# Four fused layers on eight cores: another order of weight splits and loads, and a pooled layer whose last keys are summed in fp16 parts

## The chip, the cores and the metric

The kernel runs on the 8 cores of one Trainium2 chip. Each core takes 8 of the 64 batch rows and works alone; all cores read the same weights. The metric is device time in microseconds of the slowest core. A core has TensorE (PE; its weight loads are PEld), VectorE (DVE), ScalarE (ACT), GpSimd (POOL) and SyncE (SP), which here only issues DMAs. Each runs its own instructions in the order written and meets the others at semaphores alone.

## The reference

`x` is [64, 32, 256], `cond_2048` is [64, 256]. Four layers follow one another, each added to its input:

```python
# 1: transformer block, adaLN conditioned
ada = (cond @ ada_w + ada_b)[:, None]
shift1, scale1, gate1, shift2, scale2, gate2 = split(ada, 6)
qkv = (ln(x) * (1 + scale1) + shift1) @ qkv_w + qkv_b      # 16 heads of 128
y = x + gate1 * (softmax(q @ k.T * 128**-0.5) @ v @ out_w + out_b)
y = y + gate2 * (gelu((ln(y) * (1 + scale2) + shift2) @ ffn_w1 + b1) @ ffn_w2 + b2)
x = x + y
# 2: GRU over the 32 steps, first state cond
x = x + scan(gru_cell, cond, x)
# 3: attention over 8 blocks of 4 steps, query cond
blk = x.reshape(B, 8, 4, H).sum(2);  keys = blk @ Wk.T
keys = keys / rms(keys) * rms_weight
pooled = sum(softmax(keys . cond) * blk) @ Wo.T            # one vector for all steps
x = x + layernorm(x + pooled) * ln_gamma + ln_beta
# 4: 32 Runge-Kutta steps, each four times tanh(q) @ coupling.T, driven by x[:, t]
x = x + rk4(cond, cond, x, coupling, bias)
```

## The kernel before

Features lie on the 128 partitions in KC = 2 chunks; tokens (256 a core) lie along the free axis. There is no loop on the chip: Python writes every instruction out, for each engine in its own function (`sp`, `pe`, `act`, `dve`, `pool`), and the order of the text is the order on the engine. What an instruction needs from others is a `wait_ge(semaphore, count)` in front of it.

*Layer 1.* fp32 products are made of rounded parts: a weight W is W_hi (rounded by ScalarE) plus W_lo = W − W_hi, and a product is three matmuls (`three`, L410). Attention goes over NU = 4 units `u` of four heads (loop from L548). A unit takes 768 KB of `qkv_w` for each of the two chunks (`load_unit`, L355) and 512 KB of `out_w` (`load_wo`, L366). The raw weights have two slots, so unit 2's load waits until unit 0's parts are made. W_hi is ScalarE's (`weights_high`, `weights_high1`), W_lo of chunk 0 is VectorE's (`weights_low`), W_lo of chunk 1 is GpSimd's (L1573), which also splits `out_w` (`split`, L1513), both FFN weights, `w_ih` and the coupling matrix (`J_h`, L1570 and L1576). TensorE's order in a unit is: query and key of head 0 (`project_qk(u, 0)`), in units from 1 on one pair of adaLN tiles (`ada_tiles`, L425; `ADA_UNIT` says which: GATE1 in unit 1, SCALE2 in 2, SHIFT2 in 3), then further projections, `scores`, and, one unit behind, `attend` and `head_sum`. The tiles of unit 1 wait for `ld_ada2` (L559), the second DMA of `ada_w`: 1 MB that SyncE issues after `load_wo(1)` and before the four late weights (`hh`, `wk`, `wo`, `cp`), `load_wo(2)` and `load_unit(3)`. GpSimd's instructions before unit 2's W_lo wait for all four late weights (`ld_late`, L1569), as `J_h` is made there. `keep_busy(n)` (L523) issues n matmuls on zeros into an unused bank. In the second norm, TensorE sums `x_all`, issues idle matmuls, and sums the squares (`sq`).

*Layer 2.* The GRU loop runs over `t` in 32 steps; between gate products TensorE does side work (`beside`, L713): the late inputs' products, means, and from step 20 on the fp32 products of finished blocks with `wo_c` and `wk_sb` (`block_product`, L707). State and weights go in as fp16 high and low parts (`hp`, `hh_b`). Each step: VectorE scans `hp` (event "h1"), the new state ("h") and the low part ("h2"); GpSimd adds the state to the row of `xtb` and sums blocks of four rows (`blk`, `blk_part`). The last step leaves "h1" as a scan out, for nothing there needs the parts.

*Layer 3*, from L1354 on VectorE and L778 on TensorE. VectorE completes block 7 (`blk`), TensorE makes the last two blocks' keys in fp32, then the sums of squares and the scores, then the last three blocks' projections, then the mean of the last 8 rows. Softmax and pooling give `awo` (L1387). `yt` holds the centred rows; `awo` is added in two parts (`PARTS`: rows 0 to 7, rows 8 to 31). ScalarE squares each, TensorE sums it over features (`variances`, two matmul pairs, one for each part), and ScalarE takes `Ln` and `Exp` for the reciprocal root (`frs`), both parts, before it loads the table with tanh (L1023). VectorE then makes the drive `Dr` of rows 0 to 7.

*Layer 4.* Per step four tanh evaluations; VectorE makes each tanh's fp16 low part (`low_part`, L1415), TensorE multiplies with `J_h`. What is left of layer 3 for rows 8 to 31 runs beside the first steps (`rest`).

Of the kernel before, what the change touches and what calls it, by code (L numbers as in the profile page):

```python
# [22 lines left out]
NU = 4  # L23
# [113 lines left out]
LAST_STATE = gru_at(T - 1, "h1")  # L137


def build(nc, xT, small, cond, ada_w, qkv_w, out_w, ffn_w1, ffn_w2, w_ih, w_hh, wk, wo, coup, out):  # L140
# [16 lines left out]
    with ctx:  # L157
# [48 lines left out]
        (hp, gi_b, l_end) = row(  # L206
            l_end, ("hp", [P, 2, CB, 3], F16), ("gi_b", [P, 2, T, 2, CB], F16))
# [20 lines left out]
        ADA_BANK = {SCALE1: OB[1], SHIFT1: OB[0], GATE1: SB, SCALE2: SB, SHIFT2: SB, GATE2: OB[0]}  # L228
        ADA_UNIT = {1: GATE1, 2: SCALE2, 3: SHIFT2}
# [124 lines left out]
        def _(sp):  # L354
# [21 lines left out]
            sp.dma_start(ada_sb[:, :, 0:first], ada_w[:, :, 0:first]).then_inc(ld_ada, 16)  # L376
# [1371 lines left out]
```

## Time and profile before

| | us |
|---|---|
| median of 3 runs (lowest, highest) | 310.26 (309.45, 311.25) |
| the profiled execution, of which all rows are | 309.13 |
| its span (slowest of 8 cores, core 1) | 307.4 |
| busy: PE, PEld | 240.3, 215.1 |
| busy: DVE, ACT, POOL | 224.2, 117.5, 133.6 |
| chain that ended last, by engine | DVE 45%, PE 38%, DMA 6%, issue 5%, ACT 3% |
| largest pieces of the chain | PE L415 13%, PE L693 8%, DVE L1423 6%, DMA of `ada_w` 6% |

Spans of the cores lie between 305.7 and 307.4 us. Times in rows are microseconds from the start of the span. A row of a timeline gives start, length, engine, line, operation, output and inputs, count, and in brackets how long the engine had been idle before it and whose work ended that. A row with a count above 1 covers several instructions. The granted clock is 1.00 where TensorE runs at 2.4 GHz and 0.50 at 1.2 GHz. L415 is inside `three`, so it stands for most fp32 products.

### The profile page before, as it was taken

The page shows a single profiled execution, that of the slowest core. Times are in us where ns is not written, and L with a number is a line of the kernel's source. Part 1 is how long each engine was busy: PE and PEld are TensorE (multiplying, and loading weights), DVE is VectorE, ACT ScalarE, POOL GpSimd, SP SyncE. Part 2 cuts the span into 40 slices and gives each one's busy share as a digit, 9 for nine tenths or more (in the row PEclk, how much of TensorE's full clock was granted, in tenths as well). Part 3 has the DMA queues.
Part 4 walks back from the last instruction along what each step waited for, and adds up shares of the span by engine and source line. Part 5 has one row for each costly group of instructions (what it writes and reads, how often), then busy time and mean ns, then how long its engine had stood idle before and what let it go on. Part 6 is the DMA issues. An engine that isn't in the chain of part 4 may idle for free.

```text
span 307.4 us, 11362 instructions; the slowest of 8 cores (305.7 to 307.4 us)
## 1 busy us (share of the span) xinstructions
PE 240.3 (78%) x4357; PEld 215.1 (70%) x4357; DVE 224.2 (73%) x1328; ACT 117.5 (38%) x540; POOL 133.6 (43%) x338
## 2 busy tenths in 40 slices
PE   7893999999999989988998866566666666666664
PEld 6983889898889978878987755455555555555553
DVE  3744367756655566655555469999999999999997
ACT  2662254434216545433335154432333333333331
POOL 3669479959502313232223016533333333333331
PEclk9798599999999995555555555555555555555555
DMA  6999982400000000000000000000000000000000
GB/s 133 305 310 308 337 293 84 158 3 2 0 2 0 2 3 3 2 4 3 2 4 4 0 0 3 3 3 11 3 3 3 11 3 3 3 11 3 3 3 11
DMA packets 5158, 15.72 MB, mean 51 GB/s; under 512 B 1008, under 2 KB 1392, under 8 KB 4976
## 3 DMA queue, kind: packets, MB, share of 16 engines
q1 hardware_dynamic: 5104, 15.00, 15.4%
q8 instruction: 34, 0.56, 0.7%
q14 instruction: 20, 0.16, 0.2%
HBM read 14.74 MB, written 0.26 MB: 49 GB/s over the span
## 4 chain that ended last, share of the span: by engine, by line
DVE 45%; PE 38%; DMA 6%; issue 5%; ACT 3%; POOL 1%; SPq 1%; DVEq 0%; ACTq 0%
PE ps L415 13%; PE ps L693 8%; DVE ps L1423 6%; DMA ada_sb<-ada_w 6%; DVE ps L1428 5%; DVE cubed L1437 4%; DVE th_h L1417 4%; DVE cubic L1433 4%; PE ps L703 2%; PE ps L710 2%; PE ps L507 2%; PE ps L661 2%; PE ps L428 2%; DVE s_p L1478 2%; DVE s_p L1466 2%
## 5 line engine op out<-in xcount | busy, mean ns | idle before, releaser
L811 PE MATMUL ps<-th_h,J_h 128*128 128x8 f16 x2048 | 77.7, 170 | 48.1 <-ACT th_h L1045 47.5
L811 PEld LDWEIGHTS ps<-th_h,J_h 128*128 128x128 f16 x2048 | 66.6, 105 | 59.4 <-ACT th_h L1045 58.3
L1045 ACT ACTIVATE th_h<-ps 128x16 f16<-128x16 f32 x127 | 23.4, 184 | 82.4 <-DVE ps L1423 82.3
L1437 DVE TENSOR_TENSOR_SCAN cubed<-cubic 128x64 f32<-128x64 f32 x128 | 36.3, 284 | 0.0
L693 PE MATMUL ps<-hp,hh_b 128*128 128x8 f16 x768 | 32.9, 170 | 1.6 <-DVE hp L1333 1.4
L1655 POOL TENSOR_TENSOR V__146<-Pp,Kt 128x64 f32<-128x64 f32 x32 | 10.2, 318 | 49.6 <-DVE Pp L1492 49.6
L693 PEld LDWEIGHTS ps<-hp,hh_b 128*128 128x128 f16 x768 | 27.7, 104 | 4.9 <-DVE hp L1333 1.8
L1423 DVE SCALAR_TENSOR_TENSOR ps<-ps,cubed 128x16 f32<-128x16 f32 x127 | 23.4, 185 | 1.1
L1625 POOL TENSOR_TENSOR xtb<-xtb,terms__116 128x16 f32<-128x16 f32 x32 | 7.3, 228 | 38.1 <-DVE terms__116 L1336 38.0
L1428 DVE SCALAR_TENSOR_TENSOR ps<-ps,cubed 128x16 f32<-128x16 f32 x127 | 23.5, 185 | 0.1
L1417 DVE TENSOR_TENSOR th_h<-ps,th_h 128x16 f16<-128x16 f32 x127 | 21.9, 172 | 1.0 <-ACT ps L1047 1.0
L1047 ACT ACTIVATE ps<-ps 128x16 f32<-128x16 f32 x127 | 21.4, 168 | 0.1
L1325 DVE TENSOR_TENSOR_SCAN ps<-chain,ps 128x48 f32<-128x48 f32 x32 | 8.4, 262 | 16.3 <-ACT chain L980 15.3
L1433 DVE SCALAR_TENSOR_TENSOR cubic<-ps,cubed 128x48 f32<-128x48 f32 x96 | 20.1, 209 | 0.0
L415 PE MATMUL ps<-x_hi,W_hi 128*128 128x256 f32 x60 | 19.2, 319 | 0.1
L415 PE MATMUL ps<-x_hi,W_lo 128*128 128x256 f32 x60 | 17.8, 297 | 0.0
L415 PE MATMUL ps<-x_lo,W_hi 128*128 128x256 f32 x60 | 17.7, 295 | 0.0
L526 PE MATMUL ps<-idle 128*128 128x128 bf16 x205 | 15.4, 241 | 1.0 <-DVE idle L1057 1.0
L703 PE MATMUL ps<-hp,hh_b 128*128 128x8 f16 (+1 forms) x256 | 15.9, 180 | 0.0
L1101 DVE TENSOR_SCALAR qk<-ps,vec 128x256 f32<-128x256 f32 x16 | 7.7, 483 | 11.0 <-PE ps L415 10.1
L980 ACT ACTIVATE chain<-ps 128x16 f32<-128x16 f32 x32 | 6.2, 193 | 24.9 <-PE ps L693 24.7
L870 ACT ACTIVATE qk<-ps,vec 128x256 f32<-128x256 f32 x16 | 7.6, 474 | 20.7 <-PE ps L415 19.8
(238 smaller groups left out, 686.4 us busy)
## 6 DMA issues: line engine op xcount, KB each, us to landing
raw<-qkv_w SPq DMA_DIRECT2D x6, 768.0 KB, 11.3
raw_wo<-out_w SPq DMA_DIRECT2D x4, 512.0 KB, 10.8
raw<-qkv_w SPq DMA_DIRECT2D x3, 512.0 KB, 8.1
ada_sb<-ada_w SPq DMA_DIRECT2D x1, 1024.0 KB, 13.1
f_raw<-ffn_w SPq DMA_DIRECT2D x2, 512.0 KB, 8.9
f_raw<-ffn_w SPq DMA_DIRECT2D x1, 1024.0 KB, 6.0
hh<-w_hh SPq DMA_DIRECT2D x1, 768.0 KB, 13.7
ih_raw<-w_ih SPq DMA_DIRECT2D x1, 768.0 KB, 4.8
```

Of the source, the lines that this page charges most:

```text
L415: r = pe.matmul(out_, lhsT, rhs, start=first and i == 0, stop=last and i == n - 1, skip_group_check=skip)
L526: pe.matmul(ps[:, IDLE_BANK, 0:P], idle[:, :], idle[:, :], start=True, stop=True)
L693: r = pe.matmul(gate_sum(gate, t)[:, c, :], hh_b[:, w_, k, ms], hp[:, part, k * B:k * B + B, 2], start=False, stop=part == 1 and k == KC - ...
L703: r = pe.matmul(state_sums(t)[:, 0:n, c * B:c * B + B], hh_b[:, w_, k, ms], hp[:, 0:n, k * B:k * B + B, 2], start=False, stop=w_ == 0 and ...
L811: return pe.matmul(to[:, c * B:c * B + B], J_h[:, w_, kk, c * P:c * P + P], th_h[:, k % 2, part, kk * B:kk * B + B], start=first, stop=las ...
L1045: act.activation(th_h[:, k % 2, 0, :], before, ACT.Tanh).then_inc(rk_act, 1)
L1047: act.activation(th_ps, point, ACT.Tanh).then_inc(rk_act, 1)
L1417: inc(TT(th_h[:, k % 2, 1, :], th_ps if t or k > 1 else th[:, :], th_h[:, k % 2, 0, :], Su))
L1423: inc(STT(before, high_part, scale, wz, M, Ad))
L1428: inc(STT(point, couplings(k), scale, wz, M, Ad))
L1433: inc(STT(places(k + 1), couplings(k).unsqueeze(2).to_broadcast(shape), scale, wz.unsqueeze(2).to_broadcast(shape), M, Ad))
L1437: inc(dve.tensor_tensor_scan(flat(cubed[:, :, :]), factors(k), addends(k), 0.0, M, Ad))
```

## The change

- *Loads.* The first part of `ada_w` is issued by ScalarE at its start. The second part is two DMAs: GATE1's 256 KB after `load_wo(1)`, and the rest after `load_unit(3)`; then `load_wo(2)`, the four late weights, `load_wo(3)`.
- *adaLN pairs.* GATE1 is made in unit 2, SCALE2 in unit 3, SHIFT2 between the two sums of the second norm, for eight idle matmuls less. Unit 1 has none.
- *GpSimd.* `J_h` and the FFN's first weights are split in unit 3, `ffn_w2` after the units. Behind them it makes fp16 parts of `wk_sb` and `wo_c` (`wk_p`, `wo_p`).
- *Last keys and projections.* GpSimd splits the sums of blocks 5, 6 and the input rows of block 7 into fp16 parts (`bh`). TensorE multiplies those, and adds the products with the last state's two halves (`last_state`); the fp32 products of the end go. The last GRU step makes "h1" and "h2" as every other step.
- *Layer 3's end.* The mean follows the scores directly; VectorE centres the last rows before the pooling product. The late part's squares are made by ScalarE (chunk 0) and VectorE (chunk 1), added, and summed by one matmul pair fewer. The late `Exp` goes behind the table load, into the first Runge-Kutta step. Before that step VectorE makes the drive of row 0 alone, and rows 1 to 7 within it; the first copy of q and the first low part are made earlier.

```diff
# constants
-LAST_STATE = gru_at(T - 1, "h1")
+LAST_STATE = gru_at(T - 1, "h")
-        ADA_UNIT = {1: GATE1, 2: SCALE2, 3: SHIFT2}
+        ADA_UNIT = {2: GATE1, 3: SCALE2}
# SyncE
-            sp.dma_start(ada_sb[:, :, 0:first], ada_w[:, :, 0:first]).then_inc(ld_ada, 16)
...
             load_wo(1)
-            sp.dma_start(ada_sb[:, :, first:], ada_w[:, :, first:]).then_inc(ld_ada2, 16)
+            for own in (slice(2 * P * GATE1, 2 * P * GATE1 + 2 * P), slice(2 * P * SHIFT2, 12 * P)):
+                sp.dma_start(ada_sb[:, :, own], ada_w[:, :, own]).then_inc(ld_ada2 if own.start == 2 * P * GATE1 else ld_ada3, 16)
+                if own.start == 2 * P * GATE1:
+                    load_unit(3)
+            load_wo(2)
             for dst, src in ((hh, w_hh), (wk_sb, wk), (wo_sb, wo), (cp, coup)):
                 sp.dma_start(dst[:, :, :], src).then_inc(ld_late, 16)
-            load_wo(2)
-            load_unit(3)
             load_wo(3)
# TensorE, units and second norm
-                if u:
+                if u in ADA_UNIT:
                     pe.wait_ge(soft, at(u - 1, SOFT, "sub"))
-                    if u == 1:
-                        pe.wait_ge(ld_ada2, 16)
+                    pe.wait_ge(ld_ada2 if u == 2 else ld_ada3, 16)
                     ada_tiles(ADA_UNIT[u])
...
-            keep_busy(IDLE[4])
+            ada_tiles(SHIFT2)
+            keep_busy(IDLE[4] - 8)
# TensorE, layer 3
-            pe.wait_ge(blk_s, 1)
-            for i in range(KC * KC):
-                r = block_product(last_key_ps, wk_sb, i, KEY_BLOCKS, NBLK)
-            r.then_inc(l_pe, 1)
+            def known_part(to, weights, first):
+                for c in range(KC):
+                    for k in range(KC):
+                        for w_, part in ((1, 0), (0, 0), (0, 1)):
+                            pe.matmul(to[:, c, first:, :].rearrange("p n b -> p (n b)"), weights[:, w_, k, c * P:c * P + P],
+                                      bh[:, part, k, first - PROJ_BLOCKS:, :].rearrange("p n b -> p (n b)"),
...
+            pe.wait_ge(bh_s, 6)
+            pe.wait_ge(wp_s, 4)
+            known_part(*last_blocks[0])
+            pe.wait_ge(keys_act, 2)
+            known_part(*last_blocks[1])
+            pe.wait_ge(gru_dve, gru_at(T - 1, "h1"))
+            last_state(last_key_ps, wk_p, 1, 0)
+            last_state(last_key_ps, wk_p, 0, 0)
+            pe.wait_ge(gru_dve, gru_at(T - 1, "h2"))
+            last_state(last_key_ps, wk_p, 0, 1).then_inc(l_pe, 1)
+            last_state(proj_ps, wo_p, 1, 0)
+            last_state(proj_ps, wo_p, 0, 0)
+            last_state(proj_ps, wo_p, 0, 1).then_inc(l_pe, 1)
...
-            for i in range(KC * KC):
-                r = block_product(proj_ps, wo_c, i, PROJ_BLOCKS, NBLK)
...
+            pe.wait_ge(l_dve, 17)
+            pe.matmul(variances(1), ones[:, :], yt2[:, PARTS[1], 0, :], start=True, stop=True).then_inc(l_pe, 1)
# ScalarE
+            act.dma_start(ada_sb[:, :, 0:first], ada_w[:, :, 0:first]).then_inc(ld_ada, 16)
...
+            act.activation(yt2[:, PARTS[1], 0, :], yt[:, PARTS[1], 0, :], ACT.Square).then_inc(l_act, 1)
+            log(0)
+            root(0)
+            log(1)
             act.preload_act_table_set(EXP_TANH)
...
+                    if (t, k) == (0, 2):
+                        root(1)
# VectorE
+            ada_add(SHIFT2)
...
+            def rk_start():
+                dve.wait_ge(rk_set, 2)
+                dve.tensor_copy(places(1), ...).then_inc(rk_dve, 1)
+                dve.wait_ge(rk_act, at(0, RK_ACT, "th1"))
+                TT(th_h[:, 1, 1, :], th[:, :], th_h[:, 1, 0, :], Su).then_inc(rk_dve, 1)
...
+            for c in range(KC):
+                step(TT(yt[:, late, c, :], yt[:, late, c, :], awo[:, c, :].unsqueeze(1).to_broadcast([P, n_late, B]), Ad))
+            rk_start()
+            dve.wait_ge(l_dve, 16)
+            TT(yt2[:, late, 1, :], yt[:, late, 1, :], yt[:, late, 1, :], M).then_inc(sq_s, 1)
+            dve.wait_ge(l_act, 6)
+            dve.wait_ge(sq_s, 1)
+            step(TT(yt2[:, late, 0, :], yt2[:, late, 0, :], yt2[:, late, 1, :], Ad))
+            def drive(rows, n):
+                for c in range(KC):
+                    r = STT(yt2[:, rows, c, :], yt[:, rows, c, :], gb[:, c:c + 1], frs[:, rows, :], M, M)
+                step(r)
+                dve.wait_ge(l_dve, n)
+                TT(Dr[:, rows, :, :], Dr[:, rows, :, :], yt2[:, rows, :, :], Ad).then_inc(drv, 1)
...
+            drive(slice(0, 1), 18)
...
+                if t == 0:
+                    drive(slice(1, ROWS), 19)
                 low_part(2)
# GpSimd
-                if u == 2:
-                    pool.wait_ge(ld_late, 64)
-                    TS(J_h[:, 0, :, :], cp[:, :, :], 1.0, None, M).then_inc(jsp, 1)
                 for third in range(3):
                     pool.wait_ge(whi1, 3 * (u - 1) + third + 1)
                     TT(W_lo[:, s, 1, third, :], ...).then_inc(wlo1, 1)
-                if u == 2:
+                if u == NU - 1:
+                    pool.wait_ge(ld_late, 64)
+                    TS(J_h[:, 0, :, :], cp[:, :, :], 1.0, None, M).then_inc(jsp, 1)
...
+            pool.wait_ge(wosp, NU)
+            for i, (into, src) in enumerate(((wk_p, wk_sb), (wo_p, wo_c))):
+                TS(into[:, 0, :, :], src[:, :, :], 1.0, None, M).then_inc(wp_s, 1)
+                TT(into[:, 1, :, :], src[:, :, :], into[:, 0, :, :], Su).then_inc(wp_s, 1)
...
+            def block_parts(i, src):
+                TS(bh[:, 0, :, i, :], src, 1.0, None, M).then_inc(bh_s, 1)
+                pool.wait_ge(bh_s, 2 * i + 1)
+                TT(bh[:, 1, :, i, :], src, bh[:, 0, :, i, :], Su).then_inc(bh_s, 1)
```

## Rows read from the trace of the kernel before

**Rows 1.** TensorE's timeline, 31 to 65 us: start, length, engine, line, what, bracket: idle before.

```profile
31.46 1.85 PE L428 MATMUL ps<-cnd,ada_sb 128*128 128x8 f32 x8 [5.30 <-DMA ada_sb<-ada_w]
33.16 0.56 PE L415 MATMUL ps<-x_hi,W_hi 128*128 128x256 f32 x1
...
48.22 0.28 PE L415 MATMUL ps<-x_hi,W_hi 128*128 128x256 f32 x1
...
51.53 0.36 PE L415 MATMUL ps<-x_hi,W_hi 128*128 128x256 f32 x1
...
64.67 0.28 PE L415 MATMUL ps<-x_hi,W_hi 128*128 128x256 f32 x1
```

**Rows 2.** Windows, TensorE alone: stretch, its length, busy, records, granted clock, DMA share, GB/s.

```profile
10.00:16.00 6.00, 6.00 (x58) 0.72 0.99 303
...
31.40:38.00 6.60, 6.54 (x43) 0.50 1.00 332
...
48.00:64.70 16.70, 16.43 (x177) 1.00 0.32 111
```

**Rows 3.** ScalarE's timeline, 14 to 115 us.

```profile
26.04 0.62 ACT L863 ACTIVATE W_hi<-raw 128x512 fp32r<-128x512 f32 x1
```

**Rows 4.** SyncE's timeline, issuing DMAs, 28 to 31 us.

```profile
28.77 1.38 SPq L364 DMA_DIRECT2D raw<-qkv_w  x2
```

**Rows 5.** DMA issues from 29.3 to 30.5 us: count, KB each, us to landing.

```profile
raw<-qkv_w SPq DMA_DIRECT2D x2, 768.0 KB, 12.1
```

**Rows 6.** GpSimd's timeline, 36 to 99 us.

```profile
36.10 1.49 POOL L1570 TENSOR_SCALAR J_h<-cp 128x512 f16<-128x512 f32 x1 [4.16 <-DMA cp<-coup]
...
41.73 1.64 POOL L1576 TENSOR_TENSOR J_h<-cp,J_h 128x512 f16<-128x512 f32 x1
...
56.73 4.67 POOL L1573 TENSOR_TENSOR W_lo<-raw,W_hi 128x512 fp32r<-128x512 f32 x3
...
97.80 1.28 POOL L1597 TENSOR_TENSOR xo<-xo,x_all 128x512 f32<-128x512 f32 x1 [16.38 <-DVE x_lo L1079]
```

**Rows 7.** TensorE's timeline at the start and in the second norm.

```profile
8.46 1.92 PE L428 MATMUL ps<-cnd,ada_sb 128*128 128x8 f32 x16 [0.89 <-DMA ada_sb<-ada_w]
...
91.71 1.17 PE L526 MATMUL ps<-idle 128*128 128x128 bf16 x18
```

**Rows 8.** Timeline of all engines in the FFN, 101 to 113 us.

```profile
102.01 1.04 POOL L1608 TENSOR_TENSOR wo_c<-wo_sb,wo_m 128x512 f32<-128x512 f32 x1
...
102.69 0.64 DVE L1250 TENSOR_TENSOR g_lo<-gel,g_hi 128x256 fp32r<-128x256 f32 x1 [0.84 <-ACT g_hi L945]
...
108.39 0.43 DVE L1250 TENSOR_TENSOR g_lo<-gel,g_hi 128x256 fp32r<-128x256 f32 x1 [0.99 <-ACT g_hi L945]
...
112.11 1.09 POOL L1614 TENSOR_TENSOR xtb<-ysc,xo 128x176 f32<-128x176 f32 x2 [9.06 <-DVE ysc L1274]
```

**Rows 9.** Timeline of all engines around the pooled layer, 165 to 182 us.

```profile
165.27 0.46 PE L693 MATMUL ps<-hp,hh_b 128*128 128x8 f16 x12
...
168.66 1.89 PE L710 MATMUL ps<-blk,wk_sb 128*128 128x16 f32 x8 [1.20 <-DVE blk L1354]
...
174.71 0.29 DVE L1380 TENSOR_TENSOR s_bp<-ps,s_at 128x128 f32<-128x128 f32 x1 [0.47 <-PE ps L710]
...
175.60 0.17 DVE L1387 TENSOR_TENSOR awo<-att,s_sum 128x16 f32<-128x16 f32 x1
...
176.41 0.56 DVE L1391 TENSOR_TENSOR yt<-yt,awo 128x384 f32<-128x384 f32 x1
...
176.57 2.65 PE L802 MATMUL ps<-yt,ones 128*128 128x64 f32 x8 [0.98 <-ACT yt L1017]
...
179.26 0.42 ACT L1020 ACTIVATE frs<-ps,eps_t 128x192 f32<-128x192 f32 x1 [0.94 <-PE ps L802]
...
180.10 1.28 ACT L1023 ACT_TABLE_LOAD   x1
...
181.68 0.18 DVE L1417 TENSOR_TENSOR th_h<-ps,th_h 128x16 f16<-128x16 f32 x1 [1.02 <-ACT ps L1047]
```

More of the change, by code:

```diff
@@ L192, in build @@
         assert r_end <= perm + 2 * slot + HU * D * 4
+        wk_p, wo_p, r_end = row(perm + 2 * slot + HU * D * 4, ("wk_p", [P, 2, KC, D], F16), ("wo_p", [P, 2, KC, D], F16))
+        assert r_end <= perm + 2 * slot + 2 * HU * D * 4
         f1_raw1, r_end = row(f_top, ("f1_raw1", [P, MLP], F32))
@@ L227, in build @@
         UP = (0, 1, 2)
-        ADA_BANK = {SCALE1: OB[1], SHIFT1: OB[0], GATE1: SB, SCALE2: SB, SHIFT2: SB, GATE2: OB[0]}
-        ADA_UNIT = {1: GATE1, 2: SCALE2, 3: SHIFT2}
+        ADA_BANK = {SCALE1: OB[1], SHIFT1: OB[0], GATE1: SB, SCALE2: SB, SHIFT2: QB[1], GATE2: OB[0]}
+        ADA_UNIT = {2: GATE1, 3: SCALE2}
         GI_BANK = {"r": 0, "z": 2, "n": 5}
@@ L775, in _, with last_state @@
                         ahead(i, gate, t + 1)
-            pe.wait_ge(blk_s, 1)
-            for i in range(KC * KC):
-                r = block_product(last_key_ps, wk_sb, i, KEY_BLOCKS, NBLK)
-            r.then_inc(l_pe, 1)
+            last_blocks = ((last_key_ps, wk_p, KEY_BLOCKS), (proj_ps, wo_p, PROJ_BLOCKS))
+            def known_part(to, weights, first):
[4 more added lines that the diff above has]
+                                      bh[:, part, k, first - PROJ_BLOCKS:, :].rearrange("p n b -> p (n b)"),
+                                      start=c + k == 0 and w_ == 1, stop=False, skip_group_check=True)
+            def last_state(to, weights, w_, part):
+                for c in range(KC):
+                    for k in range(KC):
+                        r = pe.matmul(to[:, c, NBLK - 1, :], weights[:, w_, k, c * P:c * P + P], hp[:, part, k * B:k * B + B, 2],
+                                      start=False, stop=part == 1 and k == KC - 1, skip_group_check=True)
+                return r
+            pe.wait_ge(bh_s, 6)
[11 more added lines that the diff above has]
+            last_state(proj_ps, wo_p, 0, 1).then_inc(l_pe, 1)
             pe.wait_ge(l_dve, 2)
@@ L1389, in _ @@
-            dve.wait_ge(l_dve, 12)
-            def pooled(rows):
-                step(TT(yt[:, rows, :, :], yt[:, rows, :, :], awo[:, :, :].unsqueeze(1).to_broadcast([P, rows.stop - rows.start, KC, B]), Ad))
-            pooled(PARTS[0])
-            dve.wait_ge(l_pe, 5)
-            step(centre(T - ROWS, ps[:, MEAN_BANK, 0:ROWS * B]))
-            dve.wait_ge(l_dve, 14)
-            pooled(PARTS[1])
-            dve.wait_ge(l_act, 8)
-            for c in range(KC):
-                r = STT(yt2[:, 0:ROWS, c, :], yt[:, 0:ROWS, c, :], gb[:, c:c + 1], frs[:, 0:ROWS, :], M, M)
@@ L1402, in _ @@
-            step(r)
-            dve.wait_ge(l_prep, 9)
-            dve.wait_ge(l_dve, 16)
-            TT(Dr[:, 0:ROWS, :, :], Dr[:, 0:ROWS, :, :], yt2[:, 0:ROWS, :, :], Ad).then_inc(drv, 1)
+            dve.wait_ge(l_dve, 13)
+            early, late = PARTS
+            n_late = late.stop - late.start
+            step(TT(yt[:, early, :, :], yt[:, early, :, :], awo[:, :, :].unsqueeze(1).to_broadcast([P, ROWS, KC, B]), Ad))
+            for c in range(KC):
+                step(TT(yt[:, late, c, :], yt[:, late, c, :], awo[:, c, :].unsqueeze(1).to_broadcast([P, n_late, B]), Ad))
```

111 lines of the change are left out of this document (57 added, 54 removed).

## The prediction

> **What bounds the kernel now.** I read the chain of waits first. It names four stages one after another: attention with the FFN (to about 113 us), the GRU loop, the pooled layer between 168 and 181 us, and 32 Runge-Kutta steps. The last stage and the GRU are left as they are but for their edges, so the question is what the first and third lose. In the chain one piece is a transfer: the second part of `ada_w`. TensorE's timeline shows what it costs [rows 1]: before its first adaLN tile of unit 1 the engine had been idle for 5.30 us, and the reader is to see that this is the only bracket there with a DMA behind it. The tile itself took 1.85 us, and the projections after it start at 33.16, while unit 2's like piece starts at 51.53 right behind a tile that did not wait. The windows by stage give the clock [rows 2]: 0.50 granted (the 1.2 GHz level) from 31.4 to 38 us, after the idle stretch, against 1.00 (2.4 GHz) from 48 to 64.7 us with the engine busy throughout. So attention is bound by TensorE with one hole in it, and the pooled layer by a chain in which engines hand small work to each other.
>
> **Unit 1, the large term.** After the change unit 1 has no tile and no wait for `ada_w`. Its second projection can follow the first at 31.46 − 5.30 = 26.16 instead of 33.16: 7.00 us. From that point to its end unit 1 took 48.22 − 33.16 = 15.06 us; unit 2, which issues the same kinds of work from its second projection on, took 64.67 − 51.53 = 13.14 [rows 1]. The difference, 1.92, is what the low clock cost, and it goes with the hole. So unit 2 starts at 26.16 + 13.14 = 39.30 instead of 48.22: **8.92 us**. Units 2 and 3 keep one tile each.
>
> What could be late next? ScalarE: it read unit 2's weights, the second half at 26.04, without idling [rows 3], so they had landed. SyncE's queue: `load_unit(3)` now stands ahead of the last 768 KB of `ada_w`, of `load_wo(2)` and of the four late weights, all of which wait behind its two semaphores. It issues no later than at 28.77 [rows 4], as less stands ahead of it; with the 12.1 us to landing [rows 5] the weights are there at 41 at the latest, about when unit 2's first query frees ScalarE for them; I expect them well before. The 256 KB for GATE1 are issued at once and are needed at 41; those for SCALE2 at 57. GpSimd: today it waits 4.16 us for `cp` before it may split unit 2's weights, at 36.10 [rows 6]. With `J_h` moved to unit 3 it goes on at 36.10 − 4.16 = 31.94, and three W_lo parts (4.67, as unit 3's) end at 36.6, ahead of the 39.30 at which TensorE wants two of them. Without that move they would end 1.49 + 4.67 after 36.10, at 42.3: the reorder is what keeps 3 of the 8.92 us. Next it waits for head sums at about 42, splits `wo` (half as many bytes as W_lo's three parts), and has unit 3's W_lo ready near 50, where TensorE needs them at 64.67 − 8.92 = 55.8. `J_h` (1.49 + 1.64), both FFN halves, `f2` and `ih` then queue in unit 3; GpSimd's 16.38 us of idleness before 97.80 hold that. I cost these moves at nothing; if GpSimd's cover is gone, each us that it is behind in unit 1 costs one.
>
> **Start.** The first part of `ada_w` is issued by ScalarE rather than third on SyncE. TensorE idled 0.89 us for it [rows 7], so at most that is won; as it now runs beside `xT`, whose norm comes first, as much may be lost. I take 0.2 won, nearer to neither end. *Weighed:* the Trainium skill, "DMA: Bandwidth & Descriptors", section "Issuing engines are not separate DMA queues", says that transfers from several engines share the same 16 DMA engines, so that a second issuer saves only issue time. By that this term is nearly zero; the sum would be 0.2 us worse.
>
> **Second norm.** SHIFT2's tile comes between the two sums. Sixteen tile matmuls took 1.92, so eight cost about 0.96; eight of the 18 idle matmuls (1.17 for all) go, 0.52 [rows 7]. The rest, 0.44, stands in the wait for the squares. VectorE's two adds wait beside the `Ln` and `Exp`. Cost 0, bounds 0 and 0.44.
>
> **FFN and GRU.** GpSimd gets four more passes over 128x512 (`wk_p`, `wo_p`): 2 x (1.49 + 1.64) = 6.3 us by `J_h`'s own rows [rows 6], in front of the late `xtb` rows. There it is idle for 9.06 [rows 8], so it isn't late. But it then works while VectorE makes the low parts of the FFN, and such a pass took 0.64 beside a GpSimd pass against 0.43 alone [rows 8]. All but the last have time to spare, as TensorE takes them an up-projection later; the last, at 108.39, is on the path: 0.2 us. With two small splits of block sums in the GRU loop I take **0.3 lost**, bounds 0 and 1.1.
>
> **The pooled layer.** Four steps, all at the low clock.
> (1) Today the last keys are eight fp32 matmuls from 168.66, 1.89 us, end 170.55 [rows 9]. Instead TensorE issues 36 fp16 matmuls before the keys are whole: 24 from block sums split by GpSimd, 12 on the last state's halves. Twelve fp16 matmuls with their tail took 0.46, so at most 1.38, nearer 1.2 without the tails. They start when GpSimd's parts are ready; in the wait for the last state it makes them of the block's first three rows, two small operations: about 168.2, an estimate. The last GRU step's added scan and subtraction (a step has them already) end beside that. End 169.4: 1.15 won, bounds 0.5 and 1.5.
> (2) The projection's fp32 matmuls (`block_product` again) no longer stand between scores and mean. VectorE waited 0.47 for them before 174.71; the exponential is now last, and the centring of the last rows is done in that wait. 0.13 won, bounds 0 and 0.47.
> (3) From `awo` (175.60) the path ran over the late add (0.56), both variances (2.65), `Ln` (0.42), `Exp` and a table load (1.28), to VectorE's low part at 181.68, 6.08 us [rows 9]. The late variance now takes one pass, not two, as the halves of the square are added first: two of the four wide matmuls go, 0.7 us by the share of the 2.65. Its `Exp`, about as long as the 0.42, moves behind the load: 0.4. The added square and add on VectorE (half tiles, 0.35 each by the 0.56 for a whole one) run beside the first variance; a few tenths may stick out. 1.1 won, bounds 0.5 and 1.3.
> (4) The drive of rows 1 to 7, three operations each below the 0.56 of a 24-row one, moves into the first Runge-Kutta step, just ahead of the low part that TensorE waits for. The table load may end before they do: 0.3 lost, bounds 0 and 0.8.
> Sum 1.15 + 0.13 + 1.1 − 0.3 = 2.1; I take **2.0**, bounds 0.2 and 2.9.
>
> **Sum.** −8.92 − 0.2 + 0.3 − 2.0 = −10.8 us. The profiled execution took 309.13 (span 307.4); it becomes 298.3. The median of the runs shown is 310.26, 1.13 above it; from there **299.5**, which I predict.
>
> **Rivals.**
> *The wait moves.* TensorE leaves unit 1's hole only to wait for something that the hole had covered: GpSimd's W_lo of unit 2, or unit 3's weights. For it: GpSimd is the fuller engine there, and it idled 4.16 us on a DMA. Against: the 2.7 us of slack above. Price 3 to 5 of the 8.92: 303.5.
> *The tail does not do what it says.* The tanh chain still starts when it did, as GpSimd's parts come late or the moved drive eats the gain. For: many hand-overs, each priced from neighbours. Against: two fp32 groups do leave the path [rows 9]. Price 2: 301.5.
> *VectorE is shut out.* GpSimd is free at 112.11 − 9.06 = 103.05; its four new passes end 6.26 later at 109.3, the last begun at 107.7 (all before the shift). If VectorE's last low part, due at 108.39, has to wait for that end, it costs 0.9 instead of 0.2: 300.2. For: 0.64 against 0.43; against: only a third was lost there. *Weighed:* the Trainium skill, "SBUF — State Buffer", section "Who interferes with whom", says that a VectorE instruction with two SBUF inputs and a GpSimd one that reads SBUF exclude each other, the later blocking until the other is through. By that this case would be the forecast; the 0.64 in the trace is less than a full block.
> *Slower: the clock.* If the granted clock fell to 0.50 in the longer unbroken stretch from 26 to 104 us, TensorE's attention and FFN work would go at the pace of the 15.06 against 13.14, and worse where all of it is cold. Between 33.16 and 38 the low level cost 1.92 us in 4.84, 0.4 for each us [rows 1, 2]. It decides once the loss passes 10.8 us, after 27 us at the low level; all 78 would cost 31: 330. For: it was at 0.72 on average from 10 to 16 us, with TensorE busy all the time. Against: 1.00 from 48 to 64.7 with the same density [rows 2].
>
> **How the numbers follow.** Forecast 0.76, the wait moves 0.10, the tail 0.07, shut out 0.04, clock 0.03. Bounds of the forecast alone: the terms' ends seldom meet, 297.3 to 301.5. The range of 297.0 to 303.0 takes in the tail and lock cases and part of the moved wait. About 0.5% (1.5 us) is what a measurement of this kernel tells from no change; only the clock case and the far end of the moved wait come to 308.7 or more: faster 0.94, same 0.03, slower 0.03.
>
> **What would show it.** No DMA bracket before TensorE's first tile, which stands in unit 2 near 42; granted clock 1.00 from 16 us on; unit 2's first projection near 39 and the second norm's sums some 9 us earlier; GpSimd's W_lo of unit 2 ending before 37. In the tail, the last keys' copy 0.8 to 1.3 us closer to the last state, and from the last state to the first table load's end some 2.3 us less. Wrong would be: an idle bracket over 1 us before any projection of units 1 to 3, W_lo named as releaser, or a tail as long as before.

## The result, and the profile after

The changed kernel takes 300.45 us (median of 4, 299.06 to 300.59), the kernel before 310.29 (median of 4) on the same chip: ratio 0.967, interval 0.963 to 0.971, a gain of 9.8 us. Forecast was 299.5. The profiled execution took 299.06 (forecast 298.3); its span fell from 307.4 to 297.3. Executions in which the cores of one die show a lower granted clock and a longer span are left out of all ratios, medians and means here.

TensorE's timeline after the change answers to [rows 1]; columns as there:

```profile
30.37 0.71 PE L510 MATMUL ps<-BD,V 128*128 128x128 f32 x4 [0.58 <-DVE BD L1177]
...
39.52 0.28 PE L418 MATMUL ps<-x_hi,W_hi 128*128 128x256 f32 x1
...
41.68 0.96 PE L431 MATMUL ps<-cnd,ada_sb 128*128 128x8 f32 x8
42.49 0.36 PE L418 MATMUL ps<-x_hi,W_hi 128*128 128x256 f32 x1
...
55.64 0.28 PE L418 MATMUL ps<-x_hi,W_hi 128*128 128x256 f32 x1
...
57.80 0.96 PE L431 MATMUL ps<-cnd,ada_sb 128*128 128x8 f32 x8
```

The first tile after the start stands in unit 2, at 41.68, with no bracket. In the kernel before, unit 2's tile was this row:

```profile
50.72 0.95 PE L428 MATMUL ps<-cnd,ada_sb 128*128 128x8 f32 x8
```

It began at 50.72, and unit 3's at 66.83, so both come 9.04 and 9.03 us earlier on this core; over the eight cores unit 2's tile comes 8.7 us earlier on average. The windows have the columns of [rows 2], with the busy times of PE, PEld, DVE, ACT and POOL before the clock:

```profile
10.00:16.00 6.00, 6.00 (x58) 5.94 (x58) 5.14 (x11) 4.66 (x9) 4.95 (x8) 0.72 1.03 305
...
31.40:38.00 6.60, 6.60 (x73) 5.68 (x72) 4.33 (x8) 2.53 (x6) 4.90 (x4) 1.00 0.94 266
...
48.00:64.70 16.70, 16.70 (x194) 15.18 (x192) 10.44 (x23) 6.21 (x13) 16.37 (x14) 1.00 0.41 148
```

From 31.4 to 38 us the grant rose from 0.50 to 1.00 (2.4 GHz): TensorE was busy there before too (6.54 of 6.60 us), but behind the 5.30 us of idleness that are now gone. From 16 to 104 us the grant is 1.00 throughout. GpSimd's timeline, beside [rows 6]:

```profile
31.63 4.67 POOL L1619 TENSOR_TENSOR W_lo<-raw,W_hi 128x512 fp32r<-128x512 f32 x3
...
49.91 1.93 POOL L1622 TENSOR_SCALAR J_h<-cp 128x512 f16<-128x512 f32 x1
...
75.17 2.24 POOL L1572 TENSOR_TENSOR ih_lo<-ih_raw,ih_hi 128x512 f16<-128x512 f32 x2
89.58 1.30 POOL L1644 TENSOR_TENSOR xo<-xo,x_all 128x512 f32<-128x512 f32 x1 [12.17 <-DVE x_lo L1117]
```

W_lo of unit 2 ends at 36.30, before TensorE's 39.52, and `J_h` no longer waits for `cp`. But not all of the 9.04 us reaches the end. TensorE's row of the second norm's first sum, of the kernel before and of the changed one:

```profile
90.74 1.13 PE L422 MATMUL ps<-x_all,ones 128*128 128x256 f32 x4 [0.35 <-DVE x_all L1230]
```

```profile
82.52 1.13 PE L425 MATMUL ps<-x_all,ones 128*128 128x256 f32 x4 [0.35 <-DVE x_all L1269]
```

It comes 8.22 earlier. GpSimd's and VectorE's timelines before that sum, first of the kernel before, then VectorE's of the changed one, show what became of 0.8 us:

```profile
79.62 1.79 POOL L1522 TENSOR_TENSOR ih_lo<-ih_raw,ih_hi 128x512 f16<-128x512 f32 x2
...
84.25 0.68 DVE L1158 TENSOR_TENSOR hh_b<-hh,hh_b 128x512 f16<-128x512 f32 x1
```

```profile
75.30 1.58 DVE L1196 TENSOR_TENSOR hh_b<-hh,hh_b 128x512 f16<-128x512 f32 x1
...
77.20 0.76 DVE L1196 TENSOR_TENSOR hh_b<-hh,hh_b 128x512 f16<-128x512 f32 x1
```

The same instruction on the same tile takes 1.58 instead of 0.68. It now starts 0.13 us after GpSimd's `ih_lo` (75.17; the first of its two instructions takes 1.16, to 76.33) and ends at 76.88, 0.55 behind it; in the kernel before GpSimd had finished its split at 81.41. All eight cores show 1.58 to 1.60 here, and 0.68 before.

All engines at the FFN's end and in the pooled layer, beside [rows 8, 9]:

```profile
97.70 1.67 POOL L1660 TENSOR_SCALAR wo_p<-wo_c 128x512 f16<-128x512 f32 x1
...
98.78 0.43 DVE L1290 TENSOR_TENSOR g_lo<-gel,g_hi 128x256 fp32r<-128x256 f32 x1 [0.77 <-ACT g_hi L973]
...
99.45 1.17 POOL L1662 TENSOR_TENSOR wo_p<-wo_c,wo_p 128x512 f16<-128x512 f32 x1
...
100.19 0.71 DVE L1290 TENSOR_TENSOR g_lo<-gel,g_hi 128x256 fp32r<-128x256 f32 x1 [0.99 <-ACT g_hi L973]
...
159.84 0.19 DVE L1370 TENSOR_TENSOR terms__118<-gains,terms__118 128x16 f32<-128x16 f32 x1 [0.16 <-ACT gains L1014]
159.96 0.30 DVE L1372 TENSOR_TENSOR_SCAN hp<-gains,terms__118 128x48 f16<-128x48 f32 x1
...
160.21 0.49 PE L787 MATMUL ps<-bh,wk_p 128*128 128x16 f16 x12 [0.62 <-POOL bh L1675]
...
160.46 0.23 DVE L1375 TENSOR_TENSOR_SCAN terms__118<-za,terms__118 128x32 f32<-128x32 f32 x1 [0.20 <-DVE hp L1372]
...
161.37 0.19 DVE L1404 COPY keys<-ps 128x32 f32<-128x32 f32 x1 [0.46 <-PE ps L795]
...
165.34 0.29 DVE L1422 TENSOR_TENSOR s_bp<-ps,s_at 128x128 f32<-128x128 f32 x1
...
166.24 0.17 DVE L1429 TENSOR_TENSOR awo<-att,s_sum 128x16 f32<-128x16 f32 x1
...
168.24 1.01 PE L829 MATMUL ps<-yt,ones 128*128 128x192 f32 x2
169.29 0.42 ACT L1050 ACTIVATE frs<-ps,eps_t 128x192 f32<-128x192 f32 x1 [0.40 <-PE ps L829]
169.73 1.28 ACT L1059 ACT_TABLE_LOAD   x1
...
171.54 0.16 DVE L1466 TENSOR_TENSOR th_h<-ps,th_h 128x16 f16<-128x16 f32 x1
```

Two rows of the kernel before that [rows 9] do not show:

```profile
167.72 0.19 DVE L1330 TENSOR_TENSOR terms__116<-gains,terms__116 128x16 f32<-128x16 f32 x1 [0.16 <-ACT gains L986]
...
170.59 0.19 DVE L1364 COPY keys<-ps 128x32 f32<-128x32 f32 x1 [1.98 <-PE ps L710]
```

The last `g_lo` took 0.71 instead of 0.43. From the GRU's last product with the gains (`zh` in the expectations; 159.84, in the kernel before 167.72) to the first Runge-Kutta low part (171.54; before 181.68) it is now 11.70 us instead of 13.96: 2.26 won.

So the 10.1 us of span are: 9.04 up to unit 2's tile, −0.81 at `hh_b`, 0 in the second norm (from its first sum to its second 2.42 us in both), −0.30 at the FFN's end, −0.04 in the GRU, +2.26 in the pooled layer, and nothing after it. Their sum is 10.15.

### The profile page after: what moved, and what is told of

Read it like the earlier page. It is cut to its first block, busy times and chain, and to the rows that moved or that the text cites. A ratio compares the mean times of both kernels' runs of the same rounds, so it can differ in the third digit from the quotient of the medians.

```text
span 297.3 us, 11426 instructions; the slowest of 8 cores (296.2 to 297.3 us)
## 1 busy us (share of the span) xinstructions
PE 233.9 (79%) x4379; PEld 208.8 (70%) x4379; DVE 228.1 (77%) x1335; ACT 117.6 (40%) x540; POOL 141.3 (48%) x348
## 4 chain that ended last, share of the span: by engine, by line
DVE 48%; PE 40%; issue 5%; ACT 3%; DMA 2%; POOL 1%; SPq 0%; DVEq 0%; POOLq 0%; ACTq 0%
PE ps L418 15%; PE ps L696 8%; DVE ps L1472 7%; DVE ps L1477 5%; DVE cubed L1486 5%; DVE th_h L1466 4%; DVE cubic L1482 4%; PE ps L706 2%; DMA vec<-small 2%; PE ps L510 2%; PE ps L529 2%; PE ps L431 2%; DVE s_p L1528 2%; DVE BD L1177 2%; PE ps L664 2%
## 5 line engine op out<-in xcount | busy, mean ns | idle before, releaser
L1720 POOL TENSOR_TENSOR V__149<-Pp,Kt 128x64 f32<-128x64 f32 x32 | 10.2, 317 | 49.5 <-DVE Pp L1542 49.5
L418 PE MATMUL ps<-x_hi,W_hi 128*128 128x256 f32 x60 | 18.0, 301 | 0.1
L418 PE MATMUL ps<-x_hi,W_lo 128*128 128x256 f32 x60 | 16.9, 282 | 0.0
L418 PE MATMUL ps<-x_lo,W_hi 128*128 128x256 f32 x60 | 16.9, 282 | 0.0
L529 PE MATMUL ps<-idle 128*128 128x128 bf16 x197 | 14.7, 239 | 1.0 <-DVE idle L1095 1.0
L1750 POOL TENSOR_TENSOR mm__150<-cubic 128x16 f32<-128x16 f32 x32 | 7.9, 246 | 14.7 <-DVE cubic L1509 14.7
L529 PEld LDWEIGHTS ps<-idle 128*128 128x128 bf16 x197 | 13.6, 110 | 1.3 <-DVE idle L1095 1.0
```

What stands on the lines that cost most here:

```text
L418: r = pe.matmul(out_, lhsT, rhs, start=first and i == 0, stop=last and i == n - 1, skip_group_check=skip)
L529: pe.matmul(ps[:, IDLE_BANK, 0:P], idle[:, :], idle[:, :], start=True, stop=True)
```

## The experiments

Ratios are to the kernel before, with 95% intervals. The changed kernel itself, run again as `changed_again`, took 299.33, ratio 0.968 (0.967 to 0.970), and is the measure for its variants. The slowest core's time does not tell differences under about 0.5 us; the span averaged over the eight cores and all executions kept tells 0.1 to 0.2. By that mean the changed kernel wins 9.75 us (306.47 to 296.72).

### Each half alone

`pooled_alone` keeps the pooled layer, the late variance and GpSimd's new passes, with attention as before; `units_alone` is the rest of the change.

```
pooled_alone:  ADA_UNIT = {1: GATE1, 2: SCALE2, 3: SHIFT2}; old load order; old GpSimd order
units_alone:   LAST_STATE = gru_at(T - 1, "h1"); no wk_p, wo_p, bh; old pooled layer
```

> The kernel before with the edits of the pooled layer alone (fp16 parts of weights and blocks, last keys, late variance, drive). Theory: the two parts of the change add up, and the pooled layer gains by itself what the trace after shows from the last GRU step's zh to the low part of the first Runge-Kutta step, 13.96 against 11.70 us: 2.3, less up to 0.3 lost in the FFN: 308.0 to 308.4 beside 310.3 before. The stretch from zh to that low part should be 11.7 again. Rival: the tail gains only behind the shorter attention, for instance by another clock: 309.5 or more.

> The kernel before with the loads, adaLN pairs, GpSimd's order in the units and the second norm alone. Theory: 9.0 us are won by the tile of unit 2, 0.8 of it is lost again at the end of unit 3, where GpSimd is still splitting w_ih while VectorE makes hh_b, 0.1 in the second norm: 8.1 won, 302.2. Rival: the 0.8 come from GpSimd's fp16 passes of wk and wo or from the last part of the kernel; then 9.0 are won here: 301.3.

`pooled_alone` took 307.60, ratio 0.995 (0.993 to 0.997): about 1.5 us won, 0.9 to 2.1, a little less than the theory's 1.9 to 2.3. The stretch from `zh` to the low part is 11.70 or 11.71 on every core, as expected. `units_alone` took 300.94, ratio 0.973 (0.971 to 0.975): 8.45 us won, with an interval that holds both the theory's 8.1 and the rival's 9.0. The means over the cores part them: 1.69 and 8.05 won. These sum to 9.74, what the whole change gives, so the halves do not lean on each other. `units_alone` has none of GpSimd's new fp16 passes, yet its traces have the long `hh_b` (1.59 to 1.61). The loss lies in the first half's own new timing.

### GpSimd's order and the load order

`old_gpsimd_order` puts `J_h` back ahead of unit 2's W_lo, and the FFN and `wo` splits back ahead of unit 3's W_lo, all else as changed. `ada_moved_alone` also puts the loads behind `wo(1)` back in the old order. `old_load_order` has that old order of loads with the new GpSimd order. In both, the second part of `ada_w` stays two DMAs.

```diff
+                if u == 2:
+                    pool.wait_ge(ld_late, 64)
+                    TS(J_h[:, 0, :, :], cp[:, :, :], 1.0, None, M).then_inc(jsp, 1)
                 for third in range(3):
...
```

```diff
-                if own.start == 2 * P * GATE1:
-                    load_unit(3)
-            load_wo(2)
             for dst, src in ((hh, w_hh), (wk_sb, wk), (wo_sb, wo), (cp, coup)):
                 sp.dma_start(dst[:, :, :], src).then_inc(ld_late, 16)
+            load_wo(2)
+            load_unit(3)
```

> The changed kernel, GpSimd's order in the units as before: coupling matrix and FFN halves split in unit 2, ffn_w2 ahead of the last out_w. By the prediction's term the reorder keeps 3 us: about 303.5. By the loads of the changed kernel, in which the coupling matrix is issued at 32 us and not at 21, it costs more: with 12 us to landing GpSimd can start near 44, has two W_lo parts of unit 2 near 48.5, and TensorE waits for them from 39.7: 9 us, 309 to 310, the hole back at another place.

It took 311.6, ratio 1.011 (1.004 to 1.018): about 1% slower than before the change. GpSimd's and TensorE's timelines of this run:

```profile
45.17 1.49 POOL L1620 TENSOR_SCALAR J_h<-cp 128x512 f16<-128x512 f32 x1 [12.83 <-DMA cp<-coup]
46.62 3.72 POOL L1623 TENSOR_TENSOR W_lo<-raw,W_hi 128x512 fp32r<-128x512 f32 x3
...
49.20 0.55 PE L418 MATMUL ps<-x_hi,W_hi 128*128 128x256 f32 x1 [10.10 <-issue]
```

With the new load order `cp` is issued at 31.24 and lands 13.9 us later; in the kernel before it was issued at 20.75. GpSimd stands 12.83 us in front of `J_h`, W_lo of unit 2 behind it, and TensorE has a hole of 10.10 (8.4 to 10.2 on the eight cores), longer than the one that was removed. The bracket names only the engine's own issue, but TensorE goes on 0.1 us after the second of the three W_lo parts, which ends at 49.10. From 48 to 64.7 us the granted clock was 0.70.

> The changed kernel with both the old load order behind wo(1) (all of ada_w, the four late weights, wo(2), unit 3) and the old GpSimd order (J_h ahead of unit 2's W_lo); the adaLN pairs stay in units 2, 3 and the second norm. Theory: the new load order issues cp at 32 us instead of 21, so with the old GpSimd order J_h held W_lo(2) until 46.6; with the old loads cp lands near 36 as in the kernel before, W_lo(2) starts near 37.6, and TensorE waits 2 to 4 us before unit 2's projections: 302 to 304 us, ratio 0.976 to 0.983 (the prediction's price of 3 us, for these loads). Rival (the GpSimd order costs as much with any load order): ratio at 1.00 to 1.01, as in the run with the old GpSimd order alone.

It took 308.46, ratio 0.996 (0.995 to 0.998). Both theories missed. GpSimd's timeline, then TensorE's, on the slowest core:

```profile
35.73 1.49 POOL L1619 TENSOR_SCALAR J_h<-cp 128x512 f16<-128x512 f32 x1 [4.34 <-DMA cp<-coup]
37.19 4.24 POOL L1622 TENSOR_TENSOR W_lo<-raw,W_hi 128x512 fp32r<-128x512 f32 x3
...
47.54 1.28 POOL L1564 TENSOR_SCALAR f_hi<-f_raw 128x1024 fp32r<-128x1024 f32 x1 [5.00 <-DMA f_raw<-ffn_w]
...
59.36 3.71 POOL L1622 TENSOR_TENSOR W_lo<-raw,W_hi 128x512 fp32r<-128x512 f32 x3
...
39.82 0.35 PE L417 MATMUL ps<-x_hi,W_hi 128*128 128x256 f32 x1 [0.37 <-issue]
...
61.94 0.55 PE L417 MATMUL ps<-x_hi,W_hi 128*128 128x256 f32 x1 [5.78 <-issue]
```

Ahead of unit 2 TensorE waits 0.37 us (on other cores from under 0.25 to 1.94), not 2 to 4: it needs two parts of W_lo, and the second ends at 39.71, 0.1 us before TensorE goes on. The large wait is one unit later, 5.78 us, where the old order has GpSimd wait 5.00 us for `f_raw` and then split the FFN's and `wo`'s weights before it comes to unit 3's W_lo at 59.36; two parts are done at 61.84, again 0.1 us before TensorE. On the eight cores this wait is 2.8 to 5.8. In the kernel before, that wait was covered by the hole. After it the clock costs again: from 48 to 100 us this core was granted 0.90, not 1.00.

> The changed kernel with the old load order behind wo(1), all else as changed. Theory (with the new GpSimd order nobody early waits for cp, and unit 3's weights land in time in either order): no difference from the changed kernel, ratio to the kernel before 0.966 to 0.970. Rival (the loads had to be reordered for unit 3): TensorE or ScalarE waits for unit 3's weights by a DMA near 41 to 57 us, over 1 us slower.

298.92, ratio 0.9675 (0.966 to 0.969): no difference from the changed kernel. With GpSimd in the new order, the load order is worth nothing. With GpSimd in the old order, the new loads cost some 4.5 us (1.011 against 0.996). GpSimd's order is worth 8.9 us with the old loads (0.9963 against 0.9675) and 13 with the new ones (1.011 against 0.968).

### The start

`ada_on_sync` issues the first part of `ada_w` third on SyncE again, as in the kernel before.

```diff
             sp.dma_start(vec[:, :], small).then_inc(ld_small, 16)
+            sp.dma_start(ada_sb[:, :, 0:first], ada_w[:, :, 0:first]).then_inc(ld_ada, 16)
...
-            act.dma_start(ada_sb[:, :, 0:first], ada_w[:, :, 0:first]).then_inc(ld_ada, 16)
```

> The changed kernel with the first part of ada_w issued by SyncE as before, behind the small vectors. Theory: the start won nothing, for the first projection of head 1 starts at 15.38 after against 15.32 before; the vectors landed 6.7 us after issue instead of 2.8 and held the tile: time within 0.3 of the changed kernel, 300.1 to 300.7. Rival: the start did win something that the delayed vectors and the delayed input hide: over 0.5 slower. Second rival: the delays cost, and the old place is over 0.3 faster.

300.15, ratio 0.970 (0.967 to 0.974): no difference that can be measured from the changed kernel, by the mean over the cores either (296.95 against 297.01 in the runs of the result). Moving the issue won nothing. TensorE's timeline of the changed kernel shows why:

```profile
4.32 1.18 PE L425 MATMUL ps<-x_all,ones 128*128 128x256 f32 x4 [0.43 <-DMA x_all<-xT]
...
8.45 1.95 PE L431 MATMUL ps<-cnd,ada_sb 128*128 128x8 f32 x16 [0.48 <-DMA vec<-small]
```

The wait for `ada_w` [rows 7] became one for `vec`. This load of 47 KB landed 2.5 to 3.7 us after issue on the eight cores of the kernel before, 4.5 to 6.9 in the changed one, and 2.6 to 3.6 in `ada_on_sync`, where the tile's bracket names `ada_w` again.

### What lengthens VectorE's instructions

Theory: a GpSimd operation that has begun keeps a two-input VectorE operation from finishing until it is through. `ih_after_hh` starts the second half of GpSimd's `ih` split only after both `hh_b`; `five_in_one` is that with the three edits of the single runs below, all in one kernel.

```diff
             for k in range(KC):
+                if k:
+                    pool.wait_ge(hh_dn, 2)
                 split(ih_hi[:, k, :], ih_lo[:, k, :], ih_raw[:, k, :], ihsp, False)
```

> The changed kernel once more, as the measure for the other runs of this call on the same chip: 300.2 to 300.8 us, ratio to the kernel before 0.966 to 0.971.

> The changed kernel, but GpSimd starts the second half of the ih weights' split only when VectorE has made both hh_b tiles. Theory (a GpSimd operation that started first keeps VectorE out): the first hh_b goes from 1.58 us back to about 0.68, the second norm's statistic comes 23.9 us after unit 3's adaLN tile instead of 24.7, as in the kernel before, and the time falls by 0.8 us below the changed kernel; nothing pays for it, as GpSimd is then idle for 12 us. Rival (hh_b is long for another cause, its place in the order or the engines' load on SBUF as a whole): hh_b stays at 1.5 and the time stays. Second rival: the later ih split is missed by the gate projections, and the time rises.

The changed kernel took 299.33 here, below the 300.2 to 300.8 expected, with the ratio as expected. `ih_after_hh` took 298.54, ratio 0.966 (0.9645 to 0.967): 0.8 us less, but the two intervals overlap. By the mean over the cores it is 0.72 less (296.72 to 296.00). Timelines of VectorE and GpSimd on its slowest core:

```profile
75.78 0.68 DVE L1196 TENSOR_TENSOR hh_b<-hh,hh_b 128x512 f16<-128x512 f32 x1
76.38 0.48 DVE L1182 SCALAR_TENSOR_TENSOR o_lo<-ps,vec,o_hi 128x256 fp32r<-128x256 f32 x1
76.77 0.68 DVE L1196 TENSOR_TENSOR hh_b<-hh,hh_b 128x512 f16<-128x512 f32 x1
...
77.54 0.83 POOL L1565 TENSOR_SCALAR ih_hi<-ih_raw 128x768 f16<-128x768 f32 x1 [2.74 <-DVE hh_b L1196]
```

Both `hh_b` take 0.68 on all eight cores, and this is what settles it: from unit 3's tile to the norm's first sum it is 23.96 to 24.01 us instead of 24.72 to 24.75 (23.91 to 23.93 in the kernel before). GpSimd's wait of 2.74 costs nothing.

`wk_before_ffn` makes `wk`'s parts while GpSimd waits for the second norm. `wo_after_wlo` lets the subtraction of unit 0's `wo` wait for VectorE's W_lo at 25 us. `last_sum_early` adds the last `xtb` row to the block sum one GRU step sooner.

```diff
             pool.wait_ge(gated, 4)
+            pool.wait_ge(wosp, NU)
+            weight_parts(0, wk_p, wk_sb)
             pool.wait_ge(xo_dn, 1)
```

```diff
                 pool.wait_ge(split_s, splits)
+                if late:
+                    pool.wait_ge(*late)
...
-                    split(flat(wo_hi[:, w_ % 2, :, :]), flat(wo_lo[:, w_ % 2, :, :]), flat(raw_wo[:, w_ % 2, :, :]), wosp)
+                    split(flat(wo_hi[:, w_ % 2, :, :]), flat(wo_lo[:, w_ % 2, :, :]), flat(raw_wo[:, w_ % 2, :, :]), wosp, late=(wlo0, 5) if w_ == 0 else None)
```

```diff
-                if t == T - 1:
-                    pool.wait_ge(blk_p, 3 * NBLK - 1)
-                    TT(blk_part[:, :, :], blk_part[:, :, :], xtb[:, t, :, :], Ad).then_inc(blk_p, 1)
+                if t == T - 2:
+                    pool.wait_ge(blk_p, 3 * NBLK - 2)
+                    TT(blk_part[:, :, :], blk_part[:, :, :], xtb[:, T - 1, :, :], Ad).then_inc(blk_p, 1)
+                if t == T - 1:
```

> The changed kernel, but GpSimd makes wk's fp16 parts ahead of the FFN, while it waits for the second norm, so that fewer GpSimd operations lie beside the FFN's g_lo. Theory: the last g_lo falls from 0.71 to 0.43 us and the GRU starts 0.3 us sooner after the second norm's statistic; 0.3 us of time, which is at the edge of what can be measured. Rival: wk's two operations, beside VectorE's second norm now, delay that by as much.

298.87, ratio 0.9667 (0.965 to 0.968): by the slowest core not to be told from the changed kernel; by the mean over the cores it wins 10.02 instead of 9.75. The trace agrees with the theory: the last `g_lo` takes 0.42 or 0.43 on all eight cores. The rival did not come: the second norm takes 2.42 from sum to sum still.

> The changed kernel, but GpSimd's subtraction of unit 0's wo waits for VectorE's W_lo at 25 us. Theory: that W_lo takes 0.68 on every core (in the changed kernel 0.7 to 1.65, 1.65 on two cores, where unit 1 takes 24.7 to 24.8 us from its first scores' products to the adaLN tile instead of 24.4), so the slowest core can win 0.3 to 0.4 and the others nothing: 0 to 0.4 us of time. Rival: the subtraction ends later and makes unit 1's output wait, slower.

298.78, ratio 0.9669 (0.965 to 0.9685): no difference, by the mean over the cores either (9.76 won). The theory missed in part: that W_lo takes 0.68 on five cores, but 0.75 to 1.03 on three. There it starts while GpSimd's `wo_hi` runs, an operation with one tensor input: with 0.50 us of such a pass left, W_lo took 1.04 in the changed kernel.

> The changed kernel, but GpSimd adds the last block's xtb to the block sum one step earlier, so that its last two-instruction chain ends before the GRU's last state and no GpSimd operation lies beside the hp scan. Theory (the exclusion holds at small tiles too): the hp scan goes from 0.30 to about 0.26 us, the state scan follows 0.1 to 0.2 sooner, and the time falls by 0.1 to 0.4 us. Rival (TensorE's known parts are not late, and the scans are alone anyway): no difference that can be measured, and the distance from the last gains to zh stays at 0.2 us.

298.97, ratio 0.968 (0.966 to 0.970): no difference in time; by the mean over the cores 9.87 won instead of 9.75. VectorE and TensorE at the GRU's end:

```profile
159.59 0.19 DVE L1370 TENSOR_TENSOR terms__118<-gains,terms__118 128x16 f32<-128x16 f32 x1 [0.17 <-ACT gains L1014]
159.70 0.26 DVE L1372 TENSOR_TENSOR_SCAN hp<-gains,terms__118 128x48 f16<-128x48 f32 x1
160.18 0.23 DVE L1375 TENSOR_TENSOR_SCAN terms__118<-za,terms__118 128x32 f32<-128x32 f32 x1 [0.23 <-DVE hp L1372]
...
160.99 0.19 DVE L1404 COPY keys<-ps 128x32 f32<-128x32 f32 x1 [0.36 <-PE ps L795]
...
159.65 0.49 PE L787 MATMUL ps<-bh,wk_p 128*128 128x16 f16 x12 [0.33 <-POOL bh L1675]
```

The `hp` scan is back at 0.26, as expected, but the state scan comes no sooner: its bracket, 0.20 in the changed kernel, is 0.23, and names the scan before it. GpSimd was not what it waited for. What was won is TensorE's: its wait for GpSimd's halves fell from 0.62 to 0.33, and from the product to the keys' copy it is 1.40 instead of 1.53.

> The changed kernel with four moves of GpSimd work off VectorE's path: second half of the ih split after hh_b (0.8 us), the fp16 parts of wk before the FFN instead of beside it (0.3), the subtraction of unit 0's wo behind VectorE's W_lo (0 to 0.4, depending on the core), and the sum with the last xtb one step earlier, so that the last block's mean is ready sooner (0.3). Theory: about 1.5 us below the changed kernel, 298.7 to 299.3 us. Rival (each of these is hidden, or GpSimd's delays make new waits): within 0.5 us of the changed kernel.

297.63, ratio 0.963 (0.961 to 0.964): 1.7 us below the changed kernel on the same chip, 11.5 below the kernel before, and the fastest here. The gains seen in the traces (0.8, 0.3, 0.13, and 0.2 to 0.4 on a core with a long W_lo at 25 us) give 1.2 to 1.6. The mean over the cores fell by 1.25 (296.72 to 295.47), so the traces account for it.

## Why the prediction came out as it did

The time lay 0.95 us above the forecast, well within the range, and the direction and the two large terms hold. That the sum came so near owes something to luck: GpSimd's unpriced cost and the start fell short by 1.0 us together, and unit 1 and the pooled layer gave 0.4 more than was forecast. Step by step:

- **Unit 1, 8.92 us: right, with two small errors that offset each other.** The hole and the low clock both went, and unit 1's second projection follows the first at 26.04. But from there unit 1 took 13.48, not 13.14: VectorE's W_lo at 25.09, begun beside GpSimd's split of `wo`, took 1.65 instead of 0.68 on this core, and TensorE waited 0.58 at 30.37.

```profile
25.09 1.65 DVE L1122 TENSOR_TENSOR W_lo<-raw,W_hi 128x512 fp32r<-128x512 f32 x1
```

  So unit 2's first projection came 8.70 earlier (48.22 to 39.52), by the forecast's own measure. Another 0.34 was won from there to the tile (2.50 before, 2.16 after), where in the kernel before a W_lo had taken 1.59 in the same way.
- **"The reorder is what keeps 3 of the 8.92": wrong.** In the changed kernel it keeps 13, and with the old loads 8.9. Two things were left out. The working took `cp`'s landing from the kernel before, while the same change issues it 10 us later. And it followed the old GpSimd order only as far as unit 2, where two W_lo parts suffice and, with the old loads, the wait is at most 1.9. The dear place there is unit 3, where GpSimd comes late by the FFN's weights. The sum was unharmed, as the new order covers both, but a reader who had dropped the reorder for 3 us would have lost the whole gain (ratio 1.011). The same goes for the rival "the wait moves": its price of 3 to 5 us was too low.
- **Start, 0.2 won: nothing.** The tile's wait went from `ada_w` to `vec`. The weighed sentence was nearer: by the Trainium skill, "DMA: Bandwidth & Descriptors", "Issuing engines are not separate DMA queues", a second issuer saves issue time only. The run with the load back on SyncE agrees, at 300.15.
- **Second norm, 0:** 2.42 us from sum to sum in both kernels.
- **FFN and GRU, 0.3 lost:** 0.30 and 0.04, by the mechanism named.
- **Pooled layer, 2.0 won: 2.26.** To the keys' copy 1.34 (forecast 1.15), from there to `s_bp` 0.15 (0.13), from `awo` to the first table load 1.01 (1.1), and from its start to the low part 0.23 lost (0.3). One sign was set badly: the text wanted the tail measured from the last state, but that state itself now comes 0.37 later after the last product, behind the added `hp` scan; from it to the table load's end it is 2.86 us less, not 2.3.
- **The clock, a rival: did not come.** The grant was 1.00 from 16 to 104 us.
- **Cover "at nothing" for GpSimd's moves: the term that was mis-sized.** It cost 0.8 us, not 0. The argument looked at when GpSimd must be finished and found 16 us of slack. It did not ask what GpSimd would be doing beside VectorE. VectorE's `hh_b` moved 8.95 us earlier (84.25 to 75.30) but GpSimd's `ih` split only some 4.5 (79.62 to 75.17 for its second `ih_lo`), so two stretches that had been 2.8 us apart fell on each other.

The rival "VectorE is shut out" had the mechanism and the wrong place. At the last `g_lo`, where it was priced at 0.9, a `g_lo` 0.28 longer came, as GpSimd had only 0.43 us left to run. The forecast dismissed it by misreading [rows 8]: `g_lo` at 102.69 took 0.64, ending at 103.33, and GpSimd's pass beside it ended at 103.05. That is an exclusion for nearly all of the 0.36 that GpSimd still had to go (0.21 lost), not for a third of a pass. In the changed kernel the last `g_lo` ends 0.28 after GpSimd's pass again (100.90 and 100.62), and `hh_b` 0.55 after it. The Trainium skill, "SBUF — State Buffer", section "Who interferes with whom", says that the later of the two blocks in full until the other is through. For GpSimd's passes with two inputs the traces agree: VectorE's operation ends a fixed time after GpSimd's, and the run that parts `hh_b` from GpSimd gives back 0.8 us. For two of its passes with one input they do not: the `g_lo` at 98.78 took its plain 0.43, though 0.59 us of GpSimd's `wo_p` conversion were still to come by its record. Whether the rule fails there or the record runs on past GpSimd's reading is not shown.

The bracket of 0.2 before the last state scan is not settled, nor is why `pooled_alone` gains a few tenths less than its stages show.

## What to carry to other kernels

When a hole is taken out, the engines behind it do not all move by the same amount: lay VectorE's and GpSimd's shifted stretches side by side and ask which two-input VectorE operation on the path now starts just after a GpSimd one. Price that as the GpSimd operation's remaining time (here less 0.13 to 0.15 us), not as a share. And when an order is said to be needed, follow the old order through every later stage with the new landing times before putting a price on it.

## What the runs showed of the hardware

- In the traces of all 14 runs, up to the GRU, a VectorE operation with two inputs in SBUF that began with more than 0.22 us of a two-input GpSimd pass left ended 0.54 to 0.56 us after that pass (128x512, 0.68 alone) or 0.27 to 0.29 us after it (128x256, 0.42 alone), however much was left. In one pair, begun within 0.01 us of each other, GpSimd's was lengthened instead (1.83 for 1.27). So a 128x512 subtraction took 1.02 or 1.03 with 0.48 left, 1.40 to 1.42 with 0.86, and 1.74 to 1.77 with 1.20 to 1.22; with 0.13 or less it took its plain 0.68. The lost time shows as a longer instruction, never as idle time, so no bracket names it.
- Some GpSimd operations with one tensor input do the same: with 0.50 us of `wo_hi` left, W_lo took 1.04. In the last 0.5 us of the fp16 conversions of `wk_p` and the last 0.5 to 1.0 us of those of `wo_p`, `g_lo` took its plain 0.42 or 0.43. What parts the two kinds was not tested.
- A small load can be slowed by another engine's large one: the 47 KB of `vec` landed 4.5 to 6.9 us after issue when ScalarE issued 512 KB beside it, 2.5 to 3.7 when SyncE issued those 512 KB behind it.
